# Moving the fourth head of the attention messages from VectorE to ScalarE in a graph network kernel

### Which function is being tuned?

```python
# h: 3125 x 256, after layer norm and relu
for hd in range(4):
    z = h @ W[hd].T                                   # 3125 x 64
    e = leaky_relu((z @ a_src)[edge_src] + (z @ a_dst)[edge_dst], 0.01)
    ex = exp(e - segment_max(e, edge_dst)[edge_dst])  # one weight for each edge and head
    alpha = ex / maximum(segment_sum(ex, edge_dst)[edge_dst], 1e-9)
    outs.append(segment_sum(alpha[:, None] * z[edge_src], edge_dst))
x = x + concatenate(outs, axis=1)
# second layer: layer norm, relu, one 256 x 256 weight for each of 8 edge types,
# messages gathered by (type, source) and summed by target; relu(sum + bias) is added to x
```

### Which lines change?

DVE's three pieces of a bucket now cover the first three heads (192 of 256 columns). The last head is multiplied by ACT inside `weigh`: it waits for its own exponentials, then runs one Identity activation for each tile, 128x64, whose scale is the tile's weight for that head, one value for each partition, read from `G`. PE waits for both before each piece of `aggregate`. A bucket thus has 17 new ACT instructions (the last one 8), which stand in ACT's program between the exponentials and the first four sort steps.

```diff
@@ messages(b), DVE
-                    z = g[:, :, 0:D].rearrange("p k (h d) -> p k h d", h=H)
-                    V.tensor_tensor(z, z, weights[:, ks, :].rearrange("p k (h a) -> p k h a", a=1).to_broadcast((P, n, H, DH)),
+                    z = g[:, :, 0:D - DH].rearrange("p k (h d) -> p k h d", h=H - 1)
+                    V.tensor_tensor(z, z, weights[:, ks, 0:H - 1].rearrange("p k (h a) -> p k h a", a=1).to_broadcast((P, n, H - 1, DH)),
                                     ALU.mult).then_inc(s_msg, 1)
@@ weigh(b), ACT
                 A.activation(weights[:, 0:n, :], ev[:, 0:n, :], ACT.Exp).then_inc(s_ex, 1)
                 A.activation(G[:, at:at + n, D:MW], ev[:, 0:n, :], ACT.Exp).then_inc(s_ex, 1)
+                act.wait_ge(s_ex, 2 * b + 2)
+                for k in range(n):
+                    z = G[:, at + k, D - DH:D]
+                    A.activation(z, z, ACT.Identity, scale=G[:, at + k, MW - 1:MW]).then_inc(s_msg_last, 1)
@@ aggregate(b), PE
                     pe.wait_ge(s_msg, 3 * b + m + 1)
+                    pe.wait_ge(s_msg_last, b * T + ks.stop)
                     for k in range(ks.start, ks.stop):
```

More of the change, by code:

```diff
@@ L240, in build @@
         s_srt_late = sem("late_sort_summed")
+        s_msg_last = sem("last_head_ready")
         s_oht, s_cntt, s_cnttc, s_tott = sem("target_onehots"), sem("target_counts"), sem("target_counts_copied"), sem("target_totals")
```

### What did one profiled run look like?

One profiled execution on the slowest core, in us unless ns is written; L12 is line 12 of the kernel. 1 busy time (PEld: TensorE's weight loads), 2 busy tenths in 40 slices (PEclk: granted clock), 3 DMA queues, 4 the chain that ended last, 5 costly groups with the idle time before them and its releaser, 6 DMA issues.

```text
span 1195.1 us, 17369 instructions
## 1 busy us (share of the span) xinstructions
PE 936.1 (78%) x4569; PEld 681.1 (57%) x4569; DVE 849.9 (71%) x2414; ACT 468.0 (39%) x979; POOL 805.9 (67%) x852
## 2 busy tenths in 40 slices
PE   7975999999999999999995777766776556565652
PEld 6633677777777777777774444444444334344431
DVE  6656688888988899898873787877875444444434
ACT  3800366776767665665664333333320000000000
POOL 2166677777777777777702777777777777777770
PEclk9956899999999999999998888878877687776766
DMA  5464365665655656565522333333333333333356
GB/s 182 139 204 115 113 196 163 184 193 160 195 184 162 211 163 215 162 182 184 145 80 103 106 105 105 106 105 104 103 104 106 105 105 105 105 105 104 105 94 130
DMA packets 60907, 165.49 MB, mean 138 GB/s; under 512 B 15270, under 2 KB 27654, under 8 KB 57608
## 3 DMA queue, kind: packets, MB, share of 16 engines
q0 software_dynamic: 40528, 112.46, 34.7%
q1 hardware_dynamic: 19720, 51.95, 12.4%
q10 hardware_dynamic: 592, 0.26, 0.1%
HBM read 131.70 MB, written 33.30 MB: 138 GB/s over the span
## 4 chain that ended last, share of the span: by engine, by line
POOL 42%; PE 33%; issue 15%; DVE 4%; DMA 3%; ACT 2%; DVEq 0%; POOLq 0%; ACTq 0%
POOL G L430 31%; POOL G L417 11%; PE bank L1264 11%; PE bank L1284 8%; PE bank L1170 7%; DMA G<-xt_table,idx 2%; PE bank L1325 1%; PE bank L1101 1%; PE bank L1158 1%; ACT hn L979 1%; PE bank L1157 1%; PE bank L1129 1%; DVE scratch L677 1%; DVE G L833 1%; DMA z_table<-U 1%
## 5 line engine op out<-in xcount | busy, mean ns | idle before, releaser
L430 POOL DMA_INDIRECT G<-xt_table,idx x416 | 393.8, 947 | 174.9 <-issue 122.8
L417 POOL DMA_INDIRECT G<-z_table,idx x416 | 399.8, 961 | 136.7 <-issue 127.5
L1325 PE MATMUL bank<-G,scratch 128*128 128x256 f32 x832 | 322.1, 517 | 196.9 <-DMA G<-xt_table,idx 183.7
L1325 PEld LDWEIGHTS bank<-G,scratch 128*128 128x128 f32 x832 | 186.6, 252 | 262.6 <-issue 149.0
L913 DVE TENSOR_TENSOR U<-U,bank 128x256 f32 x416 | 174.0, 418 | 210.0 <-PE bank L1325 199.4
L1264 PE MATMUL bank<-G,scratch 128*128 128x260 f32 x832 | 200.3, 399 | 24.1 <-DVE G L833 24.1
L548 DVE TENSOR_SCALAR Ls<-iota,plo,dig 125x128 f16<-125x128 f16 x800 | 187.6, 333 | 30.0 <-PE bank L1170 30.0
L1264 PEld LDWEIGHTS bank<-G,scratch 128*128 128x128 f32 x832 | 161.2, 197 | 55.1 <-issue 29.6
L952 ACT ACTIVATE Hs<-step,nphi 125x418 f16<-125x418 f16 (+1 forms) x400 | 189.6, 554 | 0.0
L1284 PE MATMUL bank<-U,hT 128*128 128x256 f32 x800 | 177.1, 379 | 1.0 <-ACT hT L1043 1.0
L1284 PEld LDWEIGHTS bank<-U,hT 128*128 128x128 f32 x800 | 150.8, 190 | 21.8 <-issue 0.8
(11 more groups left out here) (209 smaller groups left out, 518.1 us busy)
## 6 DMA issues: line engine op xcount, KB each, us to landing
xt_table<-U SPq DMA_DIRECT2D x25, 1024.0 KB, 5.9
rows<-lof_rows SPq DMA_DIRECT2D x22, 544.0 KB
G<-z_table,idx POOLq DMA_INDIRECT x416
G<-xt_table,idx POOLq DMA_INDIRECT x416, 2.7
z_table<-U SPq DMA_DIRECT2D x25, 132.0 KB, 1.8
xs<-in_x_dram SPq DMA_DIRECT2D x4, 768.0 KB, 11.3
out_dram<-xs SPq DMA_DIRECT2D x4, 640.0 KB
U<-in_L_gnn_weight_dram SPq DMA_DIRECT2D x2, 1024.0 KB, 8.1
```

The source lines that it names most:

```text
L417: pool.indirect_dma_start(G[:, b % 2 * T + k, :], None, z_table, bass.IndirectOffsetOnAxis(ap=idx0[:, q:q + 1], axis=0),).then_inc(s_g[b % ...
L430: pool.indirect_dma_start(G[:, t % (RB * K), 0:D], None, xt_table, bass.IndirectOffsetOnAxis(ap=idx1[:, t:t + 1], axis=0),).then_inc(s_g1[ ...
L1325: T_.matmul(bank[k % AB][:, 0:D], O[:, s * K + k, :], G[:, s * K + k, 0:D], start=True, stop=True).then_inc(s_agg1, 1)
```

### What were the times without the change?

| | |
|---|---|
| median of three runs | 1194.49 us (1192.28 to 1196.39) |
| profiled execution, its own time | 1196.96 us |
| its span | 1195.1 us |
| PE busy | 936.1 us (78%) |
| DVE busy | 849.9 us (71%) |
| POOL (GpSimd) busy | 805.9 us (67%) |
| ACT busy | 468.0 us (39%) |

### What happened to the run time?

Run time went up by 9.3%.

| | before | with the change |
|---|---|---|
| median | 1193.4 us (4 runs) | 1305.59 us (4 runs, 1304.54 to 1308.35) |
| ratio | | 1.0933, 95% interval 1.0903 to 1.0962 |
| span of the profiled execution | 1195.1 us | 1302.7 us |
| ACT busy | 468.0 us | 569.4 us |
| DVE busy | 849.9 us | 822.3 us |

What follows compares the result with a forecast made beforehand. PE was taken to bound most buckets of the attention loop; 48 us (buckets 3 to 13), 3 (bucket 2), 34 (14 to 23) and 1 (last) summed to 86 us more: 1280 us, 8 times in 10 between 1245 and 1318.

Steps and rivals of the forecast that it cites:

- The price of a tile: On ACT, ahead of the four sort steps: 0.25 us a tile, 4.2 us a bucket, plus 0.2 us for ACT's own wait.
- The step that was mis-sized: the granted clock: PE idling 4 us in each bucket might lower the clock and add time; the forecast assumed an unchanged clock.
- 4.4 us were forecast: Wide buckets 3 to 13: the delay before the sort steps stays in the loop, 11 x 4.4 = 48 us.
- 3.4 forecast: Narrow buckets 14 to 23: 4.4 us less some 1 us of wait they already had, 10 x 3.4 = 34 us.
- the sum of 86: Whole loop: 48 us for buckets 3 to 13, 3 for bucket 2, 34 for 14 to 23, 1 for the last.
- the terms for the first and the last buckets: Ends of the loop: 3 us more for bucket 2 and 1 us more for the last bucket.
- about 1 us for each narrow bucket: Narrow buckets: PE already waits 1.08 us for DVE's first message piece, so some 1 us of the delay is absorbed.
- The way to the other side: PE's order hides the delay, only DVE's shorter pieces show in narrow buckets: some 10 us less, 1184 us; faster 0.03.

### Why the prediction of 1280 us held, and what it priced too low

**Where the time comes from.** The prediction said that PE bounds the wide buckets, and that 17 activations of ScalarE (ACT) ahead of four sort steps would hold PE up at the sort columns and stay in the loop, for 86 us. The kernel took 1305.59 us instead of 1193.4, 112 us more, inside the range of 1245 to 1318. The main cause is that delay in ACT's program order: with the fourth head left to VectorE (DVE) and 17 unread activations put at that place, the kernel took 1307.7 us, as slow as the change. Moved behind the four sort steps, with the same work on each engine, they cost 23 us instead (1217.28 us). The trace of the change has PE waiting 3.76 us of bucket 12 for ACT's sort step. For the multiplied tiles themselves it waits 13.9 us in the whole run, all in buckets 0 and 1, where it waited 14.2 us for DVE before.

**The price of a tile.** The estimate was 0.25 us for each activation and 4.4 us for the bucket. Measured: 17 in 4.17 us, each 0.333 us long and started 0.240 us after the one before, and 4.20 us of delay to the sort steps. The Trainium skill ("ScalarE: Activation LUTs", section "What ACT_TABLE_LOAD costs") puts an ACTIVATE with immediates at 186 ns and 0.833 ns an element, each operand of one value per partition at about 93 ns more, and the overlap of neighbours at about 93 ns. By that, an estimate of 332 ns long and 239 ns apart; the trace agrees.

**The step that was mis-sized: the granted clock.** The prediction named a lower clock as a possibility and put it at nothing. In wide buckets 4.4 us were forecast and 5.54 measured (for a delay of 4.20), in narrow ones 3.4 forecast and 4.54 measured: some 1.1 us more in each of 21 buckets, about 24 us. Between the two profiled executions the change cost 107.6 us, 21 more than the sum of 86; the terms for the first and the last buckets together were 3 us too high. Between the medians, 112 us apart, the sum fell 26 short. In bucket 12 of the change the stretches are (the number after the five engines is the granted clock):

```profile
412.00:417.00 5.00, 1.65 (x8) 1.11 (x6) 3.68 (x3) 4.96 (x21) 3.78 (x5) 1.00 0.36 102
417.00:420.00 3.00, 2.55 (x9) 1.15 (x10) 0.00 (x0) 2.98 (x7) 2.39 (x3) 0.74 0.44 120
420.00:428.00 8.00, 8.00 (x34) 6.80 (x33) 4.79 (x22) 5.10 (x9) 2.11 (x3) 0.89 0.80 259
```

PE idles for 3.76 us up to 417.4. The clock is at the full 2.4 GHz (1.00) until PE has taken up its work; means of 0.74 and 0.89 follow, and from 419 to 421 us it is 0.50, which is 1.2 GHz. From 422 us on it is full again. A share of 0.26 of 3 us and 0.11 of 8 us is 1.7 us of full-speed time lost. PE's own times say much the same: from ACT's first sort step to the start of the aggregate it was 3.18 us instead of 2.73 before, and the aggregate took 8.61 us instead of 7.62, 1.4 us together; the bucket cost 1.34 us more than its delay of 4.20. With 8 activations in place of 17 PE's wait was 1.62 us, the clock of that stretch 1.00, the aggregate took 7.62 us as before, and 2.04 us of delay cost 2.05 us. So in wide buckets the delay alone is paid one for one, and the rest of the change's price came and went with the clock. That is what the Trainium skill describes in "TensorE: Matmul & The Clock Gate", section "HAM oscillation — how this bites in real kernels": a wait in each turn of a loop throttles PE again and again. The trace agrees: in the change, the granted clock of 100 us stretches of the loop was 0.91 to 0.95, where before it was 0.98 to 1.00.

**What DVE's relief was worth.** The prediction counted about 1 us for each narrow bucket as taken up by waits of PE that were there already. With 8 activations nine narrow buckets cost 1.58 us each for 2.04 us of delay. But four aggregates there took 9.19 us or more instead of 7.69, where before it was one, which is some 0.5 us a bucket (3 x 1.6 / 9); without that the cost is 1.1 us, and the waits took up 0.9, about what was forecast. DVE's own 27.6 us were worth nothing: with DVE at three heads and nobody doing the fourth, the kernel took 1196.43 us, ratio 1.0008 (0.9993 to 1.0024). The way to the other side that the prediction named, 1184 us, was therefore not open even with ACT's part free. By the trace PE has work for 99.8 us of the 100 from 240 to 340 us, in the wide buckets, and GpSimd's gathers run there with hardly a pause; in the narrow buckets DVE waits for the gathers, 6.1 us from 420 to 600 us before and 9.8 with the shorter pieces. No run took the gathers' limit away.

**ACT's share as a whole.** ACT was busy for 39% of the span, and 102 us more of work fits into the loop: with the activations behind the sort steps ACT is busy for 80% of a wide stretch and PE loses 2.0 us a bucket. By these runs the place of the work made 88 of the 112 us.

### What carries over to other kernels?

Price an addition to an engine with idle time by what stands behind it in that engine's order and how early the consumer needs it: here ACT was 60 to 70% busy in the loop, but had almost no time to spare before the four steps that PE took next, and the same instructions cost 112 us ahead of them and 23 us behind. Work taken off an engine that itself waits for another can be worth nothing: DVE's pieces ended 24.1 us of PE's waits, and a quarter less of them changed no time. And a wait put into every turn of a loop that keeps PE full can cost more than its length: look at the granted clock on both sides of it, and add what the matmuls behind it lose.

### What did the runs show of the hardware?

I had not expected that the same short wait lowers the clock in one bucket and not in the next. In the kernel with 8 activations PE waited 1.46 us in two successive narrow buckets. These are the two aggregates' surroundings in the timeline (start us, us), then the stretches around them with the granted clock (the number after the five engines):

```profile
449.10 1.47 PE L1174 MATMUL bank<-Hs,Ls 125*128 125x225 f16 x8 [1.46 <-ACT Hs L953]
450.45 7.69 PE L1268 MATMUL bank<-G,scratch 128*128 128x260 f32 x34
...
470.73 1.65 PE L1174 MATMUL bank<-Hs,Ls 125*128 125x225 f16 x8 [1.46 <-ACT Hs L953]
472.17 9.19 PE L1268 MATMUL bank<-G,scratch 128*128 128x260 f32 x34
```

```profile
446.00:462.00 16.00, 14.39 (x94) 10.71 (x93) 13.33 (x40) 12.27 (x34) 11.96 (x13) 1.00 0.64 205
468.00:484.00 16.00, 14.46 (x85) 11.07 (x83) 11.97 (x35) 10.84 (x30) 10.74 (x12) 0.89 0.63 198
```

PE is busy for as much of either stretch, and yet the clock is 1.00 in one and 0.89 in the other, and the aggregate 1.5 us longer. Waits of 1.62 us left it at 1.00 in all wide buckets of that kernel, while waits of about 4 us, as in the change, went with a lower one in every bucket: from 160 to 720 us no aggregate of the change took less than 8.25 us where 7.62 to 7.69 is full speed. What decides the case of the short waits stays open.
